# Cross-attention with a router: counts in the scores' bank, queries copied first, residual one slot later

### Which function is being tuned?

```python
x = x + self_attention(layernorm(x))
q = einsum('bsd,hde->bhse', layernorm(x), Wq)          # 16 heads of 64
k, v = einsum('bsd,hde->bhse', ctx, Wk), einsum('bsd,hde->bhse', ctx, Wv)
scores = where(tril, q @ k.T / sqrt(64), -1e30)
x = x + concat_heads(softmax(scores) @ v) @ Wo          # "residual" is this addition
gate_probs = softmax(layernorm(x) @ Wg + bg)            # 8 experts
_, top_idx = top_k(gate_probs, 2)                       # each token's row goes to its experts
x = x + sum_over_chosen_experts(gelu(x_ln @ W1 + b1) @ W2 + b2)
```

### What was edited?

The counts are written into the scores' first bank, `ps_st[0]`, behind the product with the values, and TensorE waits for `placing` ahead of the next scores (in slot 2) in place of ahead of the output product and of the rows' transposes. ScalarE copies the queries before `xT_hi` and the keys before the router's `r_xT`; the router's exponential moves behind the values' copy. VectorE adds the output product to x in the following slot, behind `normalise`, and the second tile's addition thereby falls into the next step.

```diff
@@ -715,26 +715,21 @@
                     wait(act, S["pv_product"], n - 3)
                     nc.scalar.copy(pT[:, u % 2, :, :].rearrange("p a n -> p (a n)"), ps_pt[:, :]).then_inc(S["p_copied"], 1)
 
-                if u == 0 and live(s + 2, STEPS):
-                    wait(act, S["transposed"], s + 3)
-                    nc.scalar.copy(xT_hi[:, par, :], ps_m[:, 0:TOK]).then_inc(S["xT_hi"], 1)
-                if u == 0 and live(s - 3, STEPS):
-
-                    wait(act, R["shifted"], s - 2)
-                    nc.scalar.activation(expd[:, :, :].rearrange("p t e -> p (t e)"),
-                                         shifted[:, :, :].rearrange("p t e -> p (t e)"), ACT.Exp).then_inc(R["exp"], 1)
                 if live(s + 1, STEPS):
                     wait(act, S["fill"], f + 1)
                     nc.scalar.copy(q_all[:, 1 - par, 2 * u:2 * u + 2, :].rearrange("p j n -> p (j n)"), ps_p[u % 2][:, :])\
                       .then_inc(S["filled"], 1)
-                if u == 2 and live(s - 2, STEPS):
-
-                    wait(act, R["transposed"], s - 1)
-                    nc.scalar.copy(r_xT[:, :], ps_m[:, 0:TOK]).then_inc(R["xT_copied"], 1)
+                if u == 0 and live(s + 2, STEPS):
+                    wait(act, S["transposed"], s + 3)
+                    nc.scalar.copy(xT_hi[:, par, :], ps_m[:, 0:TOK]).then_inc(S["xT_hi"], 1)
                 if live(s + 1, STEPS):
                     wait(act, S["fill"], f + 2)
                     nc.scalar.copy(k_all[:, 1 - par, 2 * u:2 * u + 2, :].rearrange("p j n -> p (j n)"),
                                    ps_p[(u + 1) % 2][:, :]).then_inc(S["filled"], 1)
+                if u == 2 and live(s - 2, STEPS):
+
+                    wait(act, R["transposed"], s - 1)
+                    nc.scalar.copy(r_xT[:, :], ps_m[:, 0:TOK]).then_inc(R["xT_copied"], 1)
                 if live(n, 4 * STEPS):
                     wait(act, S["shifted"], n + 1)
                     wait(act, S["normalised"], n - 1)
@@ -746,6 +741,11 @@
                     wait(act, S["pv_product"], 4 * s + 2 * (u // 2) - 2)
                     nc.scalar.copy(v_all[:, 1 - par, u // 2, 512 * (u % 2):512 * (u % 2) + 512], ps_p[u % 2][:, :])\
                       .then_inc(S["filled"], 1)
+                if u == 0 and live(s - 3, STEPS):
+
+                    wait(act, R["shifted"], s - 2)
+                    nc.scalar.activation(expd[:, :, :].rearrange("p t e -> p (t e)"),
+                                         shifted[:, :, :].rearrange("p t e -> p (t e)"), ACT.Exp).then_inc(R["exp"], 1)
                 if u == 3 and live(s - 2, STEPS):
 
                     if live(s - 4, STEPS):
@@ -771,8 +771,6 @@
 
             def slot(s, par, u):
                 n = 4 * s + u
-                if u == 0 and live(s - 2, STEPS):
-                    wait(dve, S["residual"], TPS * (s - 1))
                 def normalise():
                     if live(n - 1, 4 * STEPS):
                         old = (u - 1) % 2
@@ -796,12 +794,19 @@
                 if u % 2:
                     maximum()
                 normalise()
+                tile = {2: TPS * (s - 1), 0: TPS * (s - 2) + 1}.get(u)
+                if tile is not None and live(tile, TILES):
+                    wait(dve, S["out_product"], tile + 1)
+                    row = tile_of_x(tile)
+                    nc.vector.tensor_tensor(row, ps_m[:, 0:P], row, ALU.add).then_inc(S["residual"], 1)
                 if u == 2 and live(s + 3, STEPS):
                     for t in range(TPS):
                         ins = nc.vector.bn_stats(stats[:, 1 - par, t, :], tile_of_x(TPS * (s + 3) + t))
                     ins.then_inc(S["stats"], 1)
                 if u == 2 and live(s + 3, STEPS):
                     dve.wait_ge(S["stats"], s + 4)
+                if u == 0 and live(s - 2, STEPS):
+                    wait(dve, S["residual"], TPS * (s - 1))
                 if u % 2 == 0:
                     maximum()
                 if u == 1 and live(s - 2, STEPS):
@@ -841,7 +846,7 @@
                     r, q = s - 3, 1 - par
 
                     wait(dve, R["counted"], r + 1)
-                    nums = ps_m[:, 0:2 * TPS * E].rearrange("p (w t e) -> p w t e", w=2, t=TPS)
+                    nums = ps_st[0][:, 0:2 * TPS * E].rearrange("p (w t e) -> p w t e", w=2, t=TPS)
                     for t in range(TPS):
                         chain("placing", 6, r, t, tt(filled[:, t + 1, :], filled[:, t, :], nums[:, 1, t, :], ALU.add))
                     chain("placing", 6, r, 2, tt(place[:, :, :], filled[:, 0:TPS, :], nums[:, 0, :, :], ALU.add))
@@ -889,12 +894,6 @@
                                                       mean_var[:, 1 - par, t, 0:1], rstd[:, 1 - par, t:t + 1],
                                                       ALU.subtract, ALU.mult)
                     ins.then_inc(S["xn"], 1)
-                tile = {1: TPS * (s - 1), 3: TPS * (s - 1) + 1}.get(u)
-                if tile is not None and live(tile, TILES):
-                    wait(dve, S["out_product"], tile + 1)
-                    row = tile_of_x(tile)
-                    nc.vector.tensor_tensor(row, ps_m[:, 0:P], row, ALU.add).then_inc(S["residual"], 1)
-
             def body(s, par):
                 for u in range(4):
                     slot(s, par, u)
@@ -969,18 +968,11 @@
                     for a in range(4):
                         if a == 3 and r == 0 and live(n, 4 * STEPS):
                             wait(pe, S["exp"], n)
+                            if u == 2:
+                                wait(pe, R["placing"], 6 * (s - 3) + 3)
                         ins = nc.tensor.transpose(ps_pt[:, a * P:(a + 1) * P],
                                                   probs[:, r, 2 * a:2 * a + 2, :].rearrange("p b k -> p (b k)"), ident[:, :])
                     ins.then_inc(S["p_transposed"], 1)
-                if u == 1 and live(s - 3, STEPS):
-
-                    wait(pe, R["mask"], s - 2)
-                    wait(pe, S["xT_lo"], cap(s + 3, STEPS))
-                    wait(pe, S["residual"], cap(TPS * (s - 1), TILES))
-                    by_expert = taken[:, :, :].rearrange("p t e -> p (t e)")
-                    nc.tensor.matmul(ps_m[:, 0:TPS * E], tri[:, :], by_expert, start=True, stop=True)
-                    nc.tensor.matmul(ps_m[:, TPS * E:2 * TPS * E], ones[:, :], by_expert, start=True, stop=True)\
-                      .then_inc(R["counted"], 1)
                 if live(n - 3, 4 * STEPS):
 
                     owner, tile, old = ((1 - par, 0), (1 - par, 1), (1 - par, 1), (par, 0))[u] + (1 - r,)
@@ -1012,6 +1004,14 @@
                         ins = nc.tensor.matmul(ps_st[h0][:, :], ident_r[:, :], later_keys[:, :, :].rearrange("p a k -> p (a k)"),
                                                start=False, stop=True, skip_group_check=True)
                     ins.then_inc(S["scores"], 1)
+                if u == 1 and live(s - 3, STEPS):
+
+                    wait(pe, R["mask"], s - 2)
+                    wait(pe, S["exp"], cap(n, 4 * STEPS))
+                    by_expert = taken[:, :, :].rearrange("p t e -> p (t e)")
+                    nc.tensor.matmul(ps_st[0][:, 0:TPS * E], tri[:, :], by_expert, start=True, stop=True)
+                    nc.tensor.matmul(ps_st[0][:, TPS * E:2 * TPS * E], ones[:, :], by_expert, start=True, stop=True)\
+                      .then_inc(R["counted"], 1)
                 if live(s + 1, STEPS):
                     q_or_k_fill(s, par, u, 0)
                 if u == 0 and live(s + 2, STEPS):
@@ -1026,7 +1026,6 @@
 
                     wait(pe, R["xn"], s - 1)
                     wait(pe, S["residual"], cap(TPS * (s - 1) + 1, TILES))
-                    wait(pe, R["placing"], cap(6 * (s - 3) + 3, 6 * STEPS))
                     for tile in range(TPS):
                         ins = nc.tensor.transpose(ps_m[:, tile * P:(tile + 1) * P], r_xn[:, par, tile, :], ident[:, :])
                     ins.then_inc(R["transposed"], 1)
@@ -1039,7 +1038,6 @@
                         wait(pe, R["sorted"], 2 * (s - 2) + 1)
                     else:
                         wait(pe, S["xT_lo"], cap(s + 3, STEPS))
-                        wait(pe, R["placing"], 6 * (s - 3) + 3)
                     for c in range(8):
                         ins = nc.tensor.matmul(ps_m[:, 0:P], oT[:, t, c // 2, c % 2, :, :].rearrange("p b q -> p (b q)"),
                                                wo[:, c, :], start=(c == 0), stop=(c == 7))
```

### What does the profiler show before the change?

One profiled execution on the slowest core, in us unless ns is written; L12 is line 12 of the kernel. 1 busy time (PEld: TensorE's weight loads), 2 busy tenths in 40 slices (PEclk: granted clock), 3 DMA queues, 4 the chain that ended last, 5 costly groups with the idle time before them and its releaser, 6 DMA issues. The chain is left out here.

```text
span 857.2 us, 25175 instructions
## 1 busy us (share of the span) xinstructions
PE 691.3 (81%) x8931; PEld 612.5 (71%) x8931; DVE 522.6 (61%) x1578; ACT 450.8 (53%) x990; POOL 259.9 (30%) x354
## 2 busy tenths in 40 slices
PE   2888888888499999979979799999774099999940
PEld 2766666675378888868868688888663099999940
DVE  5687778776535566646646466665554167777725
ACT  2465556554356656645646456565431067767730
POOL 3112221220021122333303333222124127677750
PEclk9799999999689999999989999999985589999975
DMA  8000110001150000000000000000000522222209
GB/s 272 17 20 19 25 24 18 18 24 26 38 235 8 9 9 21 21 23 20 15 10 21 22 21 15 16 10 8 15 14 26 83 62 80 71 74 69 63 11 294
DMA packets 45459, 39.54 MB, mean 46 GB/s; under 512 B 14768, under 2 KB 41009, under 8 KB 45120
## 3 DMA queue, kind: packets, MB, share of 16 engines
q1 hardware_dynamic: 34704, 26.86, 11.1%
q0 software_dynamic: 4544, 8.47, 3.2%
q10 hardware_dynamic: 6128, 3.02, 1.4%
HBM read 24.48 MB, written 14.76 MB: 46 GB/s over the span
## 5 line engine op out<-in xcount | busy, mean ns | idle before, releaser
L1137 POOL DMA_INDIRECT results_by_token<-ex_y,ex_dest x78 | 79.1, 1013 | 25.6 <-issue 23.5
L1044 PE MATMUL ca_m<-ca_wo,ca_oT 128*128 128x128 f32 x512 | 68.4, 290 | 20.6 <-DVE ro_place L847 19.2
L1044 PEld LDWEIGHTS ca_m<-ca_wo,ca_oT 128*128 128x128 f32 x512 | 64.0, 203 | 23.5 <-DVE ro_place L847 12.9
L793 DVE TENSOR_REDUCE ca_neg_max<-ca_st 128x8 fp32r<-128x512 f32 x64 | 43.1, 677 | 54.1 <-PE ca_st L1012 50.9
L1248 PE MATMUL ex_o<-ex_w_now,ex_hT 128*128 128x128 f32 x624 | 75.7, 275 | 0.0
L741 ACT ACTIVATE ca_raised<-ca_st 128x512 f32<-128x512 f32 x64 | 38.9, 608 | 68.1 <-PE ca_st L1050 68.1
L1248 PEld LDWEIGHTS ex_o<-ex_w_now,ex_hT 128*128 128x128 f32 x624 | 72.9, 192 | 0.0
L676 POOL DMA_INDIRECT rows_by_expert<-ro_rows,ro_place_u x64 | 63.8, 997 | 22.8 <-issue 22.5
L780 DVE TENSOR_REDUCE ca_sums<-ca_raised 128x8 f32<-128x512 f32 x64 | 43.8, 684 | 43.1 <-ACT ca_raised L741 43.1
L365 DVE TENSOR_REDUCE sa_z<-sa_ps_s 128x8 f32<-128x512 f32 x64 | 43.3, 676 | 39.1 <-PE sa_ps_s L463 38.1
L1161 ACT ACTIVATE ex_hT<-ex_h,ex_b_now 128x256 f32<-128x256 f32 x156 | 61.9, 474 | 4.9 <-PE ex_h L1237 4.5
(11 more groups left out here) (199 smaller groups left out, 2047.1 us busy)
## 6 DMA issues: line engine op xcount, KB each, us to landing
ex_rows<-rows_by_expert SPq DMA_DIRECT2D x39, 130.0 KB, 2.2
w<-in_ff_w SPq DMA_DIRECT2D x2, 2048.0 KB, 10.0
co_both<-results_by_token SPq DMA_DIRECT2D x8, 512.0 KB, 7.4
ca_keys<-in_ctxT SPq DMA_DIRECT2D x16, 128.0 KB, 2.1
out_x<-x_sb ACTq DMA_DIRECT2D x8, 256.0 KB, 6.6
results_by_token<-ex_y,ex_dest POOLq DMA_INDIRECT x78, 2.3
sa_scratch_even<-sa_att SPq DMA_DIRECT2D x32, 32.0 KB, 1.6
sa_attT<-sa_scratch_even SPq DMA_DIRECT2D x8, 128.0 KB, 2.1
```

Of the source, the lines that this page charges most:

```text
L793: nc.vector.tensor_reduce(neg_max[:, u % 2, :], scores, axis=AX.X, op=ALU.max, negate=True)\
L1044: ins = nc.tensor.matmul(ps_m[:, 0:P], oT[:, t, c // 2, c % 2, :, :].rearrange("p b q -> p (b q)"), wo[:, c, :], start=(c == 0), stop=(c = ...
L1137: nc.gpsimd.indirect_dma_start(result_dram, at, y[:, q, h, :], None, bounds_check=TOPK * BATCH * SEQ - 1, oob_is_err=False)\
```

### How long did it take before?

| what | before |
|---|---|
| median of 3 runs | 851.78 us (851.7 to 866.34) |
| the profiled execution's own time | 858.99 us, span 857.2 us |
| TensorE matmul busy | 691.3 us (81%) |
| VectorE busy | 522.6 us (61%) |
| ScalarE busy | 450.8 us (53%) |
| TensorE busy, 495 to 530 us (cross-attention) | 32.28 of 35.00 us, granted clock 1.00 |
| output product (line 1044) | 68.4 us busy, 20.6 us of idle time before it, 19.2 of them until VectorE's placing |
| residual add (line 896) | 9.3 us busy, 63.3 us of waiting for the output product |

### Faster or slower?

The edit saved 3.8% of the run time.

The changed kernel took 819.46 us in the median of 4 executions (815.76 to 830.21), against 851.74 us (849.26 to 866.34) for the kernel before. The ratio is 0.962, with a 95% interval of 0.955 to 0.968, so the kernel is 3.8% faster.

The account below looks back on a forecast made before the run. TensorE, working in order, was taken to set the pace in cross-attention. Its waits of 19.2 + 3.3 + 2.4 + 1.4 summed to 26 us, of which 22 us were kept, giving 830 us, range 818 to 847.

Parts of the forecast that it names:

- the product's wait would go and would not come back at the scores: Cross-attention, slot 1: TensorE's 19.2 us wait for placing ahead of the output product goes; slot 2's scores come late enough.
- waits of a chain rarely go entirely: Discount on the summed cross-attention waits: of 26 us listed, 22 us were kept as the gain.
- copying the queries first would give half of 4.8 us: Values' fill in cross-attention: ScalarE copying the queries first halves TensorE's 4.8 us of waiting, counted as 2.4 us.
- the rows' transposes would gain 3.3 us: Rows' transposes in cross-attention: the same wait for placing, 3.3 us once, is removed.
- the counts behind the product would take 1.4 us from the mask's wait: At the mask: counts behind the probabilities' product take about half of 2.7 us, counted as 1.4 us.
- the moved residual costs nothing: VectorE's residual add in the following slot: its 0.29 us fits in 0.74 us of slack ahead of the next maximum.
- The way to a slower kernel: Residual and later xT_hi delay maxima 0.3 to 0.6 us in 32 slots, placing wait moves to scores: 860 us; chance 0.08.

### Why was the prediction right, and where its sizes were off?

The prediction was 830 us with 818 to 847 us as its range, and faster with a chance of 0.62. The kernel took 819.5 us, inside the range by only 1.5 us. The direction and the main cause were right, and the gain was larger than forecast: 32.3 us between the medians, and 28.8 us between two profiles in which equally many turns of the loop stalled, where 22 us were kept. (A stalled turn is one in which TensorE stood still without a wait that the profile names, at about 6 us each.)

The main cause is TensorE's wait for VectorE to place the router's counts, ahead of the output product. With the whole change and this one wait put back, the ratio to before was 1.002 (0.996 to 1.009): the gain was gone. With only the counts' bank and this wait changed, the kernel took 837.6 us in the median, ratio 0.974, against 0.962 for the whole change; its profile took 831.3 us against 859.0 before and 830.2 with the whole change. What the medians leave over goes with ScalarE's new order, which counts only once this wait is gone. With everything changed but that order, the kernel took 836.0 us, against 818.9 us for the whole change on the same chip.

- That the product's wait would go and would not come back at the scores: right. 19.2 us went, and 0.9 us appeared in one place. The next user of the bank comes late enough: in the loop TensorE asks for the placing within transposes that start 2.7 us behind the product's start, and the placing add ran 1.5 us behind it, while the product was under way.
- That waits of a chain rarely go entirely, so that 22 of 26 us were kept: this was the step that failed. The wait was the limit of the whole loop, not one of several: with it back, what had been saved elsewhere was lost too. A step inside a turn of the loop fell from 23.51 to 21.81 us, 1.70 us, and 1.60 of them came with the counts' part alone, where the wait itself was listed with 1.0 to 1.3 us in an undisturbed step. At one product the distance from the fill ahead of it shrank by 1.47 us where 1.31 us were listed as idle.
- The term that was left out: the slow clock behind a wait. In the last two steps the product ran for 3.75 us behind waits of 3.58 and 2.65 us, at a granted clock of 0.50, and for 2.02 us without them. These two steps together gave 7.7 us, less than the sum of both, since new waits took some back. The prediction counted their 6.2 us of waits and no slow clock.
- That copying the queries first would give half of 4.8 us: the mechanism was right, its worth was read wrongly. The stall is 0.4 us in each step. On the old kernel ScalarE's new order gave nothing (a step of 23.63 us), as TensorE's wait for placing grew from 19.2 to 22.2 us; on top of the counts' new bank it made a step 0.2 to 0.3 us shorter, 3 to 4 us in all. It is not a term to be added to the placing wait but one that the placing wait releases. The medians lie 17 us apart; the rest would be fewer stalled turns, of which the prediction knew nothing and whose cause is open.
- That the rows' transposes would gain 3.3 us: wrong. They lost the wait for placing and took up 2.2 us for the router's rows and 2.0 us for the moved residual, in the last steps, where those come late anyway.
- That the counts behind the product would take 1.4 us from the mask's wait: too much. 4.4 us became 3.9.
- That the moved residual costs nothing: right in the loop, where the maximum behind it still waited 0.54 us for the scores; in the last steps it is the 2.0 us above. With VectorE's new order alone the ratio was 0.999 (0.994 to 1.004), although VectorE's 63 us of waiting for the product shrank to 5.
- The way to a slower kernel, that the wait would only move to the scores and the residual delay the maxima: neither happened. TensorE's waits for the maxima were 1.3 us before and 1.1 us after.

### What carries over to other kernels?

When one engine waits in program order for another's late step, look at what it really needs of that step. Here the product needed only a bank that small counts were parked in, and another bank, free for longer, took the wait off a loop of 23.5 us. Such a limiting wait hid the saving ahead of it here: ScalarE's new order alone gave nothing, and without the wait it shortened each step. Count the two together, and judge neither from a run of one alone. VectorE was not the limit, and sparing it 63 us of waiting in one place gave nothing: they came back in another. Before two single executions are compared, count the stalls in both; here they were worth as much as a part of the change.

### What did the runs show of the hardware?

Executions of one kernel can differ by whole stalls of the loop's turn. Two profiles of the changed kernel had three and one of them and took 830.21 and 817.77 us, 6.2 us for each. The kernel before took 842 to 865 us on one chip. In the eight profiles one to three turns of the loop stalled, and a step across such a turn lasted 27.5 to 31 us in place of 22 to 24. TensorE's timeline of the changed kernel's second profile at such a turn:

```profile
416.87 0.39 PE L952 MATMUL ca_p<-ca_wv_lo,ca_ctx_hi 128*128 128x512 f32 x1
420.46 1.09 PE L973 MATMUL ca_pt<-ident,ca_probs 128*128 128x128 f32 x4 [3.20 <-issue]
421.48 0.69 PE L984 MATMUL ca_o<-ca_pT,ca_v 64*64 64x64 f32 x12
423.51 0.80 PE L984 MATMUL ca_o<-ca_pT,ca_v 64*64 64x64 f32 x19 [1.33 <-issue]
```

TensorE waited 3.20 and 1.33 us for nothing that the profile shows, and the transposes behind it took 1.09 us, where they take 0.60 at the full clock. In a like turn of the kernel before, the mean granted clock of the stretch after the gaps was 0.60 (the columns are those of the windows above):

```profile
492.20:496.00 3.80, 3.80 (x91) 3.56 (x91) 0.19 (x1) 1.56 (x3) 0.00 (x0) 0.60 0.02 4
```

The queues' view shows what comes with the gaps (packets, MB, share), for 414 to 424 us of the changed kernel's second profile, the stalled turn:

```profile
q8 instruction: 3, 0.05, 3.0%
```

and for 457 to 467 us, around the next turn, which did not stall:

```profile
q8 instruction: 1, 0.02, 0.9%
```

In stretches of 20 us around the turns of five profiles, the eleven stalled turns had 4 or 5 packets in this queue and the others 0 to 3. So a stalled turn goes with more loading of instructions. The Trainium skill (Runtime: NRT & Kernel Launch, "Instruction fetch mechanics") says that a taken branch to a page that isn't held forces a fetch before execution goes on; the trace agrees for the turns that stall in so far as more is fetched there, and it shows that only some of the turns do. That TensorE waits for these very packets was not tested. Which turns stall differs between executions of one kernel, and why is left open.
